# ViT tower in one kernel: patch embedding from eight shifted image copies, K = 128 and 12 fp32 matmuls instead of K = 96 and 16

### What does this kernel compute?

```python
def _patchify(x, p):                       # p = 16
    B, C, H, W = x.shape
    Hp, Wp = H // p, W // p
    xu = x.reshape(B, C, Hp, p, Wp, p).transpose(0, 1, 2, 4, 3, 5)
    return xu.reshape(B, Hp * Wp, -1)      # (B, C, Hp, Wp, p, p) read as 196 rows of 768

h = einsum('bnd,hd->bnh', _patchify(x, 16), W) + b        # (64, 196, 192), fp32
h = h + attention(layernorm(h))            # 12 heads, 196 x 196 scores each, causal
h = h + moe(layernorm(h))                  # 8 experts, top 2, capacity slots, scatter and gather
```

### What was edited?

The image is loaded as eight copies shifted by two columns each, on 128 partitions (16 pixel rows times 8 shifts), with 16 transfers an image instead of 6. ACT copies two pixels of each 16-pixel block, in six pieces an image instead of nine, into `xtok`, which now holds the 196 tokens of each step next to each other. PE does six steps of K = 128 for each half of the tokens, 12 matmuls an image instead of 16. The load of an image is split in two halves; it is issued four steps ahead of the step of its image, and each half waits until the same half of the image before it has been copied, which is done in slots 4 to 9 of that same step. A third image is loaded in the prologue. `raw2` shares its memory with `rows` and `zT`.

```diff
-TOK_STEPS = [3, 2, 2, 2, 1, 1, 1, 1, 1, 1, 1]
+TOK_STEPS = [2, 1, 1, 1, 1, 1, 1, 1, 1, 1, 1]
+PIECES = [28, 28, 42, 28, 28, 42]
+PIECE_AT = [0, 28, 56, 98, 126, 154]
-XCOLS = SIDE - 8
+XCOLS = SIDE - 14
...
-        X = sb("X", [128, GRID * SIDE + 2 * 8 * TOK])
-        ximg = X[0:96, 0:GRID * SIDE].rearrange("p (m w) -> p m w", w=SIDE)
-        xtok = X[0:96, GRID * SIDE:].rearrange("p (c n q) -> p c n q", c=2, q=8)
+        X = sb("X", [128, 3 * GRID * SIDE])
+        xblk = X[:].rearrange("p (n j w) -> p n j w", j=3, w=PATCH)
+        xtok = sb("xtok", [128, 2, 6, TOK])
...
+        def pixels_of(u):
+            return xblk[:, PIECE_AT[u]:PIECE_AT[u] + PIECES[u], :, 0:2].rearrange("p n j q -> p j q n")
+        def tokens_of(plane, u):
+            return plane[:, :, PIECE_AT[u]:PIECE_AT[u] + PIECES[u]].rearrange("p (j q) n -> p j q n", q=2)
...
             def load_x(at):
-                wait_first(sp, x_al, 9 * at.t)
                 for half in (0, 1):
-                    src = x[bass.ds(at.t, 1), :, :, 8 * half:8 * half + XCOLS].rearrange("o c h w -> (o c h) w")
-                    src = src.rearrange("(m g r) w -> g r m w", g=3, r=PATCH)
-                    for g in range(3):
-                        sp.dma_start(X[32 * g + half:32 * g + 32:2, 0:GRID * SIDE].rearrange("p (m w) -> p m w", w=SIDE)[:, :, 0:XCOLS],
-                                     src[g]).then_inc(x_in, 16)
+                    wait_first(sp, x_hi, 6 * (at.t - 1) + 3 * half + 3)
+                    m, n = 21 * half, 21
+                    rows_of = x[bass.ds(at.t, 1)].rearrange("o c h w -> (o c h) w")[m * PATCH:(m + n) * PATCH, :]
+                    for k in range(8):
+                        dst = X[k:128:8, m * SIDE:(m + n) * SIDE].rearrange("p (b w) -> p b w", w=SIDE)[:, :, 0:XCOLS]
+                        src = rows_of[:, 2 * k:2 * k + XCOLS].rearrange("(b r) w -> r b w", r=PATCH)
+                        sp.dma_start(dst, src).then_inc(x_in[half], 16)
...
+            load_x(At(1, 0))
             sp.wait_ge(fill_ready, 1)
...
-                    a = at.shift(3)
+                    a = at.shift(4)
                     if not (isinstance(a.t, int) and a.t >= IMAGES):
                         load_x(a)
                 if isinstance(at.t, int) and at.t < 2:
                     third = -(-CHUNKS // 3)
                     empty_slots((at.t + 1) * third, min((at.t + 2) * third, CHUNKS))
...
-                    half, q = n // 8, n % 8
-                    mm = pe.matmul(pACC[0:R, half * E:half * E + E], xtok[:, at.par, R * half:R * half + R, q],
-                                   wtok[:, q, :], start=(q == 0), stop=(q == 7))
+                    half, q = n // 6, n % 6
+                    mm = pe.matmul(pACC[0:R, half * E:half * E + E], xtok[:, at.par, q, R * half:R * half + R],
+                                   wtok[:, q, :], start=(q == 0), stop=(q == 5))
...
-            def align(at, n):
-                j, g = n // 3, n % 3
-                ...
-                sc.activation(dst, src, ACT.Copy).then_inc(x_al, 1)
+            def high_x(at, u):
+                if u == 0:
                     wait(sc, tok_done, at.t - 1)
+                sc.wait_ge(x_in[u // 3], 128 * (at.t + 1))
+                sc.activation(tokens_of(xtok[:, at.par], u), pixels_of(u), ACT.Copy).then_inc(x_hi, 1)
...
-                    if nxt and s >= 3:
+                    if nxt and 4 <= s < 10:
                         a = at.shift(3)
                         if not (isinstance(a.t, int) and a.t >= IMAGES):
-                            align(a, s - 3)
+                            high_x(a, s - 4)
```

More of the change, by code:

```diff
@@ L118, in build @@
         empty = sb("empty", [R, 5, ROW])
-        wtok = sb("wtok", [96, 8, E])
+        wtok = sb("wtok", [128, 6, E])
         btok = sb("btok", [R, E])
@@ L131, in build @@
         raw = sb("raw", [128, 2304])
-        raw2 = sb("raw2", [64, 2304])
-        small = sb("small", [12, 6, 256])
-        X = sb("X", [128, GRID * SIDE + 2 * 8 * TOK])
-        ximg = X[0:96, 0:GRID * SIDE].rearrange("p (m w) -> p m w", w=SIDE)
-        xtok = X[0:96, GRID * SIDE:].rearrange("p (c n q) -> p c n q", c=2, q=8)
+        small = sb("small", [12, 3, 256])
+        X = sb("X", [128, 3 * GRID * SIDE])
+        xblk = X[:].rearrange("p (n j w) -> p n j w", j=3, w=PATCH)
+        xtok = sb("xtok", [128, 2, 6, TOK])
         hbuf = sb("hbuf", [R, 2, 2, E])
@@ L180, in build @@
         hout = sb("hout", [R, 2, 2, E])
-        rows = sb("rows", [R, 2, 5, ROW])
-        zT = sb("zT", [128, 2, 3, CHUNK], F16)
+        slots = sb("slots", [128, 10 * ROW + 3 * CHUNK])
+        rows = slots[0:R, 0:10 * ROW].rearrange("p (c r e) -> p c r e", c=2, r=5)
+        zT = slots[:, 10 * ROW:].bitcast(F16).rearrange("p (c a s) -> p c a s", c=2, a=3)
+        raw2 = slots[0:64, 0:2304]
         w13t = sb("w13t", [128, 2, 4, 2 * HID], F16)
@@ L221, in build @@
         empty_out = sem("empty_out")
-        x_in = sem("x_in")
-        x_al = sem("x_al")
+        x_in = [sem(f"x_in{i}") for i in range(2)]
+        x_hi = sem("x_hi")
         tok_done = sem("tok_done")
@@ L413, in _ @@
             load_wte(2)
-            sp.wait_ge(pt_done, 17)
+            sp.wait_ge(pt_done, 13)
             for r, lo, hi in ((raw, 0, 128), (raw2, 128, E)):
@@ L499, in _ @@
             pe.wait_ge(raw2_in, 16)
-            for q in range(8):
+            for q in range(6):
                 if q >= 2:
                     pe.wait_ge(pt_act, 2 + q - 1)
-                bank = banks[0:96, q % 2, 0:E]
-                sel = raw[:, 0:768].rearrange("p (k q) -> p k q", q=8)[:, :, q]
-                sel2 = raw2[:, 0:768].rearrange("p (k q) -> p k q", q=8)[:, :, q]
+                bank = banks[:, q % 2, 0:E]
+                sel = raw[:, 0:768].rearrange("p (j k q) -> p j k q", j=3, q=2)[:, q // 2, :, q % 2]
+                sel2 = raw2[:, 0:768].rearrange("p (j k q) -> p j k q", j=3, q=2)[:, q // 2, :, q % 2]
                 pe.transpose(bank[:, 0:128], sel, id32[:]).then_inc(pt_done, 1)
@@ L525, in _ @@
                     n = 3 * q + k
-                    pe.wait_ge(pt_dve, n) if n >= 2 else pe.wait_ge(pt_act, 10)
+                    pe.wait_ge(pt_dve, n) if n >= 2 else pe.wait_ge(pt_act, 8)
                     bank = banks[:, n % 2, 0:E]
@@ L582, in tok @@
                 if i == 0:
-                    pe.wait_ge(x_al, 9 * (at.t + 1))
+                    pe.wait_ge(x_hi, 6 * (at.t + 1))
                     wait(pe, h_done, at.t)
@@ L782, in _ @@
             sc.activation(nwT[:], pT[:, 16:32].rearrange("p (a b) -> p a b", a=2), ACT.Copy, scale=W13S).then_inc(pt_act, 1)
-            for q in range(8):
+            for q in range(6):
                 sc.wait_ge(pt_done, 3 + 2 * q)
-                sc.activation(wtok[:, q, :], banks[0:96, q % 2, 0:E], ACT.Copy).then_inc(pt_act, 1)
+                sc.activation(wtok[:, q, :], banks[:, q % 2, 0:E], ACT.Copy).then_inc(pt_act, 1)
             for n in range(3 * PAIRS):
-                sc.wait_ge(pt_done, 18 + n)
+                sc.wait_ge(pt_done, 14 + n)
                 sc.activation(wo[:, 0, n, :], banks[:, n % 2, 0:E], ACT.Copy, scale=WOS).then_inc(pt_act, 1)
@@ L799, in unit2 @@
                               ACT.Copy, scale=W2S).then_inc(u2_hi, 1)
-            def align(at, n):
-                j, g = n // 3, n % 3
-                lo, hi = -(-(GRID * g - j) // 3), (GRID * g + GRID - 1 - j) // 3 + 1
-                if n == 0:
-                    sc.wait_ge(x_in, 96 * (at.t + 1))
-                    wait(sc, tok_done, at.t - 1)
[L809 to L812, removed]
-                sc.activation(dst, src, ACT.Copy).then_inc(x_al, 1)
-            for n in range(9):
-                align(At(0, 0), n)
+            def high_x(at, u):
+                if u == 0:
+                    wait(sc, tok_done, at.t - 1)
+                sc.wait_ge(x_in[u // 3], 128 * (at.t + 1))
+                sc.activation(tokens_of(xtok[:, at.par], u), pixels_of(u), ACT.Copy).then_inc(x_hi, 1)
+            for u in range(6):
+                high_x(At(0, 0), u)
             for v in range(PER_EXPERT):
@@ L819, in _ @@
                 unit2(v, v % 2, 0, v // 2)
-            for n in range(9):
-                align(At(0, 1), n)
+            for u in range(6):
+                high_x(At(0, 1), u)
             sc.wait_ge(w_sum, BY_DVE + 1)
@@ L961, in _ @@
             for n in range(3 * PAIRS):
-                ve.wait_ge(pt_act, 11 + n)
+                ve.wait_ge(pt_act, 9 + n)
                 ve.scalar_tensor_tensor(out=wo[:, 1, n, :], in0=banks[:, n % 2, 0:E], scalar=WOS, in1=wo[:, 0, n, :],
@@ L987, in _ @@
                 wte_rows()
-            ve.wait_ge(pt_act, 2 + 8 + 3 * PAIRS + 1)
+            ve.wait_ge(pt_act, 2 + 6 + 3 * PAIRS + 1)
             ve.scalar_tensor_tensor(out=avg[:], in0=pSTG[0:R, E:2 * E], scalar=1.0 / VOCAB, in1=avg[:],
```

### What did one profiled run look like?

The page is one execution under the profiler, slowest core; times in us unless marked ns, Lnnn a source line. Parts: engine busy times, 40 slices in busy tenths (PEclk is TensorE's granted clock), DMA queues, the critical chain, the costliest instruction groups (busy, mean ns, idle before and its releaser), DMA issues.

```text
span 3946.7 us, 114125 instructions
## 1 busy us (share of the span) xinstructions
PE 3531.4 (89%) x34976; PEld 2998.7 (76%) x34976; DVE 2914.9 (74%) x10920; ACT 2704.1 (69%) x8224; POOL 2231.8 (57%) x4063
## 2 busy tenths in 40 slices
PE   4489999999999999999999999999979999999994
PEld 2278888888888888888888888889846666666663
DVE  4469999988999999998899898989944444444431
ACT  1158888878888888887788888878735455455542
POOL 0036566665665656665566566656646666566664
PEclk8689999999999999999999999999989999999997
DMA  6682112112121111211212112111023333333334
GB/s 196 221 296 66 45 35 52 35 40 47 35 52 35 42 45 35 52 35 37 49 35 48 39 35 52 35 36 38 16 48 64 60 58 60 58 64 60 61 54 123
DMA packets 209004, 245.99 MB, mean 62 GB/s; under 512 B 37897, under 2 KB 188346, under 8 KB 204666
## 3 DMA queue, kind: packets, MB, share of 16 engines
q1 hardware_dynamic: 155258, 195.48, 17.9%
q0 software_dynamic: 53248, 43.84, 7.7%
HBM read 161.21 MB, written 87.61 MB: 63 GB/s over the span
## 4 chain that ended last, share of the span: by engine, by line
PE 35%; DVE 27%; issue 18%; POOL 11%; ACT 3%; DMA 2%; DVEq 1%; SPq 1%; POOLq 1%; ACTq 0%
POOL SUM L1375 7%; PE banks L650 7%; PE banks L606 5%; PE banks L588 4%; DVE PT L1018 4%; PE banks L542 4%; DVE L L1010 3%; DVE banks L996 3%; PE banks L745 3%; PE banks L614 3%; DVE L L1007 2%; PE banks L634 2%; PE banks L627 2%; DVE OT L1180 2%; DVE nm L996 1%
## 5 line engine op out<-in xcount | busy, mean ns | idle before, releaser
L1288 POOL TENSOR_SCALAR P<-P,rinv,nreg 98x98 f32<-98x98 f32 (+1 forms) x1536 | 806.0, 533 | 782.5 <-DVE rinv L1035 779.2
L1375 POOL DMA_INDIRECT SUM<-stream,desti x320 | 523.0, 1634 | 352.6 <-issue 337.8
L650 PE MATMUL banks<-wo,OT 128*98 128x192 f16 x6912 | 642.7, 248 | 20.3 <-DVE OT L1180 19.8
L852 ACT ACTIVATE P<-banks,nm 98x98 f32<-98x98 f32 (+1 forms) x1536 | 569.0, 376 | 132.7 <-DVE nm L996 129.1
L606 PE MATMUL banks<-XT,L 128*98 128x98 f16 (+1 forms) x7680 | 633.6, 230 | 1.9 <-DVE L L1010 1.9
L833 ACT ACTIVATE L<-xT,q 128x196 f16<-128x196 f32 x1536 | 617.7, 452 | 9.5
L650 PEld LDWEIGHTS banks<-wo,OT 128*98 128x98 f16 x6912 | 586.0, 125 | 40.4 <-DVE OT L1180 34.1
L542 PE MATMUL banks<-zT,w13t 128*128 128x490 f16 x2560 | 575.6, 372 | 19.3 <-DVE w2t L978 11.5
L588 PE MATMUL banks<-wtok,X 96*98 96x192 f32 x2048 | 546.9, 376 | 0.7 <-DVE hbuf L1079 0.7
L1200 DVE TENSOR_TENSOR raw<-banks,raw 128x490 f32<-128x490 f32 x256 | 171.2, 669 | 483.2 <-ACT raw L893 477.0
L606 PEld LDWEIGHTS banks<-XT,L 128*98 128x98 f16 x7680 | 520.0, 126 | 2.9 <-DVE L L1010 2.3
(11 more groups left out here) (194 smaller groups left out, 6576.0 us busy)
## 6 DMA issues: line engine op xcount, KB each, us to landing
X<-x SPq DMA_DIRECT2D x384, 189.0 KB, 3.9
stream<-L_attn_wte SPq DMA_DIRECT2D x28, 1344.0 KB, 8.2
BUF<-empty SPq DMA_DIRECT2D x64, 375.2 KB
rows<-BUF SPq DMA_DIRECT2D x64, 375.2 KB
SUM<-hout SPq DMA_DIRECT2D x64, 147.0 KB
out<-SUM SPq DMA_DIRECT2D x8, 1176.0 KB, 18.0
r<-L_ffn_w SPq DMA_DIRECT2D x64, 96.0 KB
SUM<-stream,desti POOLq DMA_INDIRECT x320, 3.4
```

What stands on the lines that cost most here:

```text
L650: mm = pe.matmul(o, OT[:, p, op, k, R * half:R * half + R], wo[:, wp, 3 * q + k, :], start=(q == 0 and half == 0 and k == 0 and (op, wp) = ...
L852: sc.activation(P[:, h % 4, cols], banks[0:R, h % 2, cols], ACT.Exp, bias=nm[:, h % 2, half:half + 1], scale=-1.0, accum_out=sums[:, h % 4 ...
L1288: po.tensor_scalar(P[:, h % 4, cols], P[:, h % 4, cols], rinv[:, h % 4, half:half + 1], nreg[:, half:half + 1], ALU.mult, ALU.mult).then_i ...
L1375: po.indirect_dma_start(SUM, bass.IndirectOffsetOnAxis(ap=desti[:, pc, m, :], axis=0), yout[:, pc, m, :], None, bounds_check=N + CHUNK - 1 ...
```

### How fast was the old version?

| what | value |
|---|---|
| time, median of 3 runs | 3926.43 us (3924.16 to 3936.04) |
| the profiled execution: its own time / its span | 3948.49 us / 3946.7 us |
| PE busy over the span | 3531.4 us, 89% |
| DVE (VectorE) busy | 2914.9 us, 74% |
| ACT busy | 2704.1 us, 69% |
| POOL busy | 2231.8 us, 57% |
| DMA | 245.99 MB, mean 62 GB/s |
| loads of `X` | 384 transfers of 189.0 KB |

### What did the forecast say?

PE and VectorE were taken to share the steady-stage limit. The terms -77 + 15 + 27 gave about -35 us, with some help from shorter weight loads -45 us: 3880 us, range 3815 to 3945 us.

### What happened to the run time?

Change in run time: +5.0%.

The changed kernel takes 4121.31 us (median of 4 runs, 4119.44 to 4128.83) against 3925.3 us before; the ratio is 1.0497, 95% interval 1.0474 to 1.052. The prediction was 3880 us, 3815 to 3945 us. The profiled execution has a span of 4117.6 us against 3946.7 us, with TensorE's mean granted clock at 0.943 instead of 0.967.

The account below looks back on a forecast made before the run.

Parts of the forecast that it names:

- 4.5 MB at 300 GB/s is 15 us of 41, which fits: Steady attention stage: an image's 4.5 MB of transfers, instead of 1.1 MB, take 15 us of its 41 us and fit.
- 1.2 us an image from 12 matmuls instead of 16: Embedding, steady stage: four fewer matmuls save PE 1.8 us an image, of which 1.2 us comes through, 77 us over 64 images.
- the weight loads: Embedding on PE: adjacent tokens may shorten weight loads; not in the -35 us sum, but some help from them makes it -45 us.
- VectorE would set the pace at 37.4 us an image: Steady stage: PE falls from 38.7 to 36.9 us an image, VectorE stays at 37.4 us and then sets the pace.
- The six ACT pieces: ACT, each image: nine pieces totalling 5.7 us give way to six smaller ones, estimated at 2.5 us; this only shortens waits.
- The start, 15 + 27 = 42 us: Beginning of the kernel: 15 us for larger prologue loads plus 27 us for the late empty slots, set against the 77 us gain.
- The mechanism of the empty slots: Step of image 1: the last 7.5 MB of empty slots is issued behind a waiting load; POOL waits, costing 25 to 30 us.
- The first scores: Prologue: three loads add some 11 MB to queues already carrying 303 GB/s; 15 us counted of the 37 us this would take.
- its 77 us: Steady stage: total gain forecast from fewer matmuls, 64 images at 1.2 us each.
- The strongest way to the other side: Whole kernel: VectorE already sets the pace, gain only 19 us, beginning costs 37 + 33 us, ending near 3977 us; slower had 0.19.

### Why was the prediction wrong?

**The main cause.** The image loads collide with VectorE's fetch of its instructions at the turn of the loop, the jump back to the start of its body of two images. Every image now loads 4.5 MB in a burst of about 25 us (counted from the image packets of the trace); its halves are released in slots 6 and 9 of a step's twelve, and it runs over the end of the step. Every second step ends with a turn of the loop; there VectorE stood still for 6.4 us instead of 1.3 us (medians of 28 turns), because the 8192-byte instruction packet that follows its branch came 5.97 us after it instead of 1.04 us. Then PE, idle for 5.7 to 6.4 us, went on at a granted clock of 0.50. With the second half of each load held back until VectorE had turned, and nothing else altered, the kernel took 3929.5 us instead of 4121.3 us, VectorE's wait was 1.3 us, and a turn of two images took 78.96 us instead of 85.31 us. 28 turns of that difference are 178 us of the 192 us; the other 13.5 us came before the first turn. It is not the volume: that kernel moves all the bytes, with the DMA engines busy 0.70 of the time, and its turn is as long as with a quarter of the image bytes (78.93 us). And the kernel before, with half an image more copied in each step, had VectorE's packet 6.87 us after the branch and took 4343.7 us; there a late image load has a part in the loss.

In sum, by the traces: the collision +178 us, the longer start +99.6 us, the 28 turns without the collision -81 us, the work after the loop -5 us. That is 191 us of the 196 us.

The Trainium skill, Runtime: NRT & Kernel Launch, section "Instruction fetch mechanics", says that a taken branch whose target isn't in the engine's current window of instruction memory forces a DMA fetch before execution goes on. The traces agree: 1.04 us between branch and packet with free queues, 5.97 us with full ones, and VectorE goes on only behind the packet. The Trainium skill, DMA: Bandwidth & Descriptors, section "Queues, rings and completion order", says that a DMA engine takes its queues in turn, a packet at a time. By that alone the fetch would stand behind little of the load; the measured 5.97 us decides, and no run here shows in which part of the path it was spent.

**"4.5 MB at 300 GB/s is 15 us of 41, which fits": the step that failed.** It put the steady stage's cost of the larger loads at nothing, and it was 178 us. It asked whether the data would be there in time, and they were: ACT never waited for pixels in the steady stage. It did not ask what else goes through the same queues while they are full. The burst was also longer, some 25 us, about 180 GB/s in 840-byte rows; I had taken the rate of a stretch in which larger transfers ran.

**1.2 us an image from 12 matmuls instead of 16: the size came out near, partly by luck.** Without the collision a turn of two images is 78.96 us against 81.86 us before, 1.45 us an image. With four matmuls put back into the kernel with the held half it took 4015.5 us, and a turn 81.91 us. But that is not the price of four matmuls. In 27 of its 28 turns PE's clock fell to 0.50, mostly for 3.4 us; in the one where it didn't the turn was 80.24 us, so at the same clock the four matmuls are worth 1.3 us a turn, 0.65 us an image, where I had 1.2 us. The other 1.6 us of the 2.9 us a turn come with the rest of the change, among it the weight loads (165 ns instead of 273 ns), for which I had put in 10 us for the whole kernel. With 16 matmuls PE also fetches nine 16 KB instruction packets a turn and its branch takes 3.6 us; with 12 in the new layout it fetches none and the branch takes 0.2 us. And 12 matmuls in the kernel before, where the fetches stayed, took 4050 us, 2.6% slower than with 16: PE stood idle for 2.6 to 3.2 us at the turn instead of 1.9 to 2.5 us, and its clock fell to 0.50 in 27 of the 28 turns instead of 5. In these runs a shorter matmul list was a gain only where the fetches went as well; that they are the reason is not shown.

**VectorE would set the pace at 37.4 us an image: near.** Without the collision an image takes 39.5 us, and VectorE is busy 422.0 us of 446 us (0.95), PE 409.9 us (0.92). The six ACT pieces take 543 ns each, 3.3 us an image, where I had 2.5 us; ACT is not the limit.

**The start, 15 + 27 = 42 us: mis-sized.** It cost 99.6 us until PE first turned its loop (387.9 us and 487.5 us). The mechanism of the empty slots was right: POOL waited 60.0 us for them, PE 53.3 us, where I had 27 us. The first scores came 38.3 us later (274.1 us instead of 235.8 us), where I had 15 us. What was missing is that both draw on the same full queues: with the empty slots written ahead of the loads, the kernel gained 22 us only, since another wait of 26.3 us took the place of the first. With a quarter of the image bytes from the fourth image on, the first turn came at 437.1 us, 50 us earlier. Had the steady stage been as I said, this alone would have used up its 77 us.

**"The strongest way to the other side", 3977 us, named the wrong danger.** It had VectorE setting the pace and the start at its full cost. VectorE's pace left a gain of 1.45 us an image, and the loss in the steady stage came from a wait that was not among the terms at all, though the trace of before has the row for it: VectorE waiting for "issue" at the top of the loop, 5 times in 446 us, 6.0 us in all.

Without the collision the change is about even: 3929.5 us, 0.997 of the 3941.4 us that the kernel before took beside it, and 4 us above its first 3925.3 us. 28 turns win 2.9 us each, 81 us, and the longer start (first turn at 474.0 us instead of 387.9 us) costs 86 us. By the two profiled executions it is 20.5 us ahead, since four turns of before took 85 to 88 us in its one, and 5 us are won after the loop.

### What carries over to other kernels?

In a kernel with a loop, a transfer that is early enough for its reader can still be in the wrong place: look at which transfers are in flight when the engines turn the loop, and at waits for "issue" on the first instruction of the body. If there is a collision, hold the transfer until an event just after the turn; here that took one wait and gave back 192 us. And price a move to more bytes by the stretch in which the queues are already full: here some 11 MB more ahead of the first scores went with 38.3 us. Before two variants are compared by their turns, look at the granted clock in each: here a turn with 3.4 us more at 0.50 was 1.2 to 1.7 us longer in the same kernel.

### What did the hardware show that I had not expected?

- Instruction fetches that follow VectorE's taken branch come 1.0 us after it with free queues and 6.0 to 6.9 us after it behind image loads.
- Whether PE fetches its loop at all changed with 16 or 12 matmuls in the new layout with the half held: nine 16 KB packets and 81.91 us a turn, or none and 78.96 us. It is not the length alone: the kernel before with 12 matmuls has the same number of PE instructions a turn as the changed one and still fetched nine. With a quarter of the bytes the same loop fetched nine for its first three turns (82.7 to 84.3 us each) and none after (78.93 us). The Trainium skill, Runtime: NRT & Kernel Launch, section "Instruction fetch mechanics", gives PE 128 KiB of instruction memory, filled in 16 KiB blocks; PE's packets of 16384 bytes agree with it, the 8192-byte ones behind VectorE's branch don't. What decides between the two ways of running is open; it was not tried.
- How long PE stood idle at a turn did not decide alone whether its clock fell. With 1.9 to 2.5 us of idle time it fell in 5 of 28 turns of the kernel before; with 2.0 to 2.5 us, in 27 of 28 turns of the new layout with the half held and 16 matmuls; with 2.6 to 3.2 us, in 27 of 28 turns of the kernel before with 12. How long it then stayed at 0.50 differed as well, 3.4 to 13.7 us, and that accounts for most of the difference between 81.86 and 86.97 us a turn: the turns of the kernel before with 10.2 us or more at 0.50 took 86.3 to 88.0 us.
